# Attention of a two-layer decoder: smaller score banks, more max banks, value product per two key tiles, bands of the max pass on VectorE

### Which function is being tuned?

```python
# a0: causal, with a bias by distance
scores = q @ k.T + rel[:, clip(i - j, 0, 128)]      # 2048 x 2048
scores = where(i >= j, scores, -inf)
# x0: cross-attention, additive mask      # 2048 x 1601
scores = q @ k.T / 4 + mask * -1e9
# a1: causal                                       # 2048 x 2048
scores = where(i >= j, q @ k.T * 0.25, -inf)
# x1: cross-attention, keys left out by a mask     # 2048 x 1601
scores = where(padding_mask, q @ k.T, -inf)
out = softmax(scores) @ v
```

### What was edited?

In the function for attention, with what belongs to it elsewhere:

- Score buffers are two banks of 512 queries in place of two of 1024. The exponential is one ScalarE instruction per 512.
- The ring of the max pass has 5 banks in place of 3.
- The v product is taken for two key tiles in a row (in x0 for one), from probs buffers of two tiles.
- In the cross-attentions the short ends of the max pass (65 keys) of up to 7 query tiles share one bank and one VectorE reduction.
- In the causal attentions the key pieces of the max pass are aligned to the diagonal end, TensorE adds no band there, and VectorE adds it (f32, read back to front) and takes the maximum in one tensor_tensor_reduce.
- In the exp pass of a0 the three band matmuls cover both blocks at once (256 columns) where these lie in one bank.
- The max units stand after each score step, and the v product in the middle of a group's steps.

```diff
     def chunks(kt):
-        return [(max(lo, first_q(kt)), hi) for lo, hi in cols_of(T, CHUNK) if hi > first_q(kt)]
+        return [(max(lo, first_q(kt)), hi) for lo, hi in cols_of(T) if hi > first_q(kt)]
...
+    GROUPS = [list(range(kt, min(kt + group, KT))) for kt in range(0, KT, group)]
...
+    def key_pieces(i):
+
+        n = (i + 1) * P
+        return [(max(hi - BANK, 0), hi) for hi in range(n, 0, -BANK)]
+
+    UNITS = []
+    if causal:
+        UNITS = [("keys", i, c, lo, hi) for i in range(NT) for c, (lo, hi) in enumerate(key_pieces(i))]
+    else:
+        whole, rest = nk // BANK, nk % BANK
+        at_once = BANK // rest
+        for i0 in range(0, NT, at_once):
+            tiles = range(i0, min(i0 + at_once, NT))
+            UNITS += [("keys", i, c, c * BANK, (c + 1) * BANK) for i in tiles for c in range(whole)]
+            UNITS.append(("rest", tiles, whole, whole * BANK, nk))
...
-    SWITCH = 5 if causal else 9
+    SWITCH = 4 if causal else 8
...
+        for g, kts in enumerate(GROUPS):
+            steps = range(FIRST_OF[kts[0]], FIRST_OF[kts[-1] + 1])
+            for n in steps:
                 events.append(("score", n))
+                if n in LATE and k + 1 < H:
+                    events += [("unit", 1, u) for u in LATE[n]]
+                if n in EARLY and k + 2 < H:
+                    events += [("unit", 2, u) for u in EARLY[n]]
+                if n == steps[len(steps) // 2]:
+                    if g > 0:
+                        events.append(("v", 0, g - 1))
+                    elif k > 0:
+                        events.append(("v", 1, NG - 1))
...
-    RING = 3
+    RING = 5
+    BANKS = 2
...
-        probs = [m.sb(f"probs{b}", [P, T]) for b in range(2)]
+        probs = [[m.sb(f"probs{b}_{n}", [P, T]) for n in range(group)] for b in range(2)]
...
-        scores = [m.ps(f"scores{b}", [P, CHUNK]) for b in range(2)]
+        scores = [m.ps(f"scores{b}", [P, BANK]) for b in range(BANKS)]
...
+                    if mode == "rel":
+                        end = min((kt + 2) * P, T)
+                        if lo < end:
+                            x0, x1 = max(lo, kt * P), min(hi, end)
+                            for t in range(PARTS):
+                                last = pe.matmul(bank[0:rows, x0 - base:x1 - base], flip[:, :],
+                                                 band_e[b][:, t, x0 - kt * P:x1 - kt * P], start=False,
+                                                 stop=True, skip_group_check=True)
...
-                    dve.tensor_reduce(max_part[:, i, c:c + 1], bank[:, 0:hi - lo], op=ALU.max,
-                                      axis=AX.X).then_inc(emptied, 1)
+                    if kind == "rest":
+                        tiles = bank[:, 0:len(at) * w].rearrange("q (i k) -> q i k", k=w)
+                        dve.tensor_reduce(max_part[:, at[0]:at[-1] + 1, c], tiles, op=ALU.max,
+                                          axis=AX.X).then_inc(emptied, 1)
+                    elif causal and hi == (at + 1) * P:
+                        band = band_m[b if mode == "rel" else 0]
+                        if not isinstance(slot, int):
+                            dve.sem_inc(passed, 1)
+                        dve.tensor_tensor_reduce(summed_sb[at_bank][:, 0:w], bank[:, 0:w], back_to_front(band, w), 1.0,
+                                                 -3.0e38, ALU.add, ALU.max,
+                                                 max_part[:, at, c:c + 1]).then_inc(emptied, 1)
+                    else:
+                        dve.tensor_reduce(max_part[:, at, c:c + 1], bank[:, 0:w], op=ALU.max,
+                                          axis=AX.X).then_inc(emptied, 1)
...
-            attention(nc, "x0a", TC, "mask", q_dram, kx_dram, v_sb, o_tok, eye, mask_sb=mask_sb,
-                      mask_flag=flag[0:1, 0:1], neg_eye=neg_eye, ident_bf=eye_bf)
+            attention(nc, "x0a", TC, "mask", q_dram, kx_dram, v_sb, o_tok, eye, mask_sb=mask_sb,
+                      mask_flag=flag[0:1, 0:1], neg_eye=neg_eye, ident_bf=eye_bf, group=1)
```

More of the change, by code:

```diff
@@ L277, in attention @@
     FIRST_OF = [min(n for n, s in enumerate(STEPS) if s[0] == kt) for kt in range(KT)] + [NC]
-    UNITS = [(i, c, lo, hi) for i in range(NT)
-             for c, (lo, hi) in enumerate(cols_of((i + 1) * P if causal else nk))]
+    GROUPS = [list(range(kt, min(kt + group, KT))) for kt in range(0, KT, group)]
+    NG = len(GROUPS)
+    def key_pieces(i):
[11 more added lines that the diff above has]
+            UNITS.append(("rest", tiles, whole, whole * BANK, nk))
@@ L280, in attention @@
     NU = len(UNITS)
-    SWITCH = 5 if causal else 9
+    SWITCH = 4 if causal else 8
     TURN = SWITCH + 2
-    weight = [T - first_q(kt) for kt in range(KT)]
-    split = NU - int(round(NU * sum(weight[:SWITCH]) / sum(weight)))
+    width = [hi - lo for _, (lo, hi) in STEPS]
+    late_steps, early_steps = range(FIRST_OF[SWITCH]), range(FIRST_OF[SWITCH], NC)
+    split = NU - int(round(NU * sum(width[n] for n in late_steps) / sum(width)))
     def shared_out(units, steps):
-        total, given, at, out = sum(weight[s] for s in steps), 0, 0, {}
-        for s in steps:
-            given += weight[s]
+        total, given, at, out = sum(width[n] for n in steps), 0, 0, {}
+        for n in steps:
+            given += width[n]
@@ L292, in shared_out @@
             end = round(len(units) * given / total)
-            out[s] = units[at:end]
+            out[n] = units[at:end]
             at = end
         return out
-    LATE = shared_out(list(range(split, NU)), range(SWITCH))
-    EARLY = shared_out(list(range(split)), range(SWITCH, KT))
+    LATE = shared_out(list(range(split, NU)), late_steps)
+    EARLY = shared_out(list(range(split)), early_steps)
     def plan(k):
         events = []
[L307 to L321, removed]
-                events.append(("score", n))
[L323 to L329, removed]
@@ new lines, in plan @@
+        for g, kts in enumerate(GROUPS):
+            steps = range(FIRST_OF[kts[0]], FIRST_OF[kts[-1] + 1])
+            for n in steps:
+                events.append(("score", n))
+                if n in LATE and k + 1 < H:
[7 more added lines that the diff above has]
+                        events.append(("v", 1, NG - 1))
+            if 2 in kts and k > 0:
@@ L330, in plan @@
                 events.append(("out", 1))
-            if kt == TURN and k + 1 < H:
+            if TURN in kts and k + 1 < H:
                 events.append(("max", 1))
         return events
-    RING = 3
+    RING = 5
+    BANKS = 2
     PER_HEAD = NU + 2
-    assert PER_HEAD % RING == 0 and NC % 2 == 0
+    PAD = -2 * PER_HEAD % RING
+    assert 2 * NC % BANKS == 0
     def is_slot(event):
@@ L349, in start_of, with bank_of, freed_by @@
         return START[h] if isinstance(h, int) else (h - 1) * PER_HEAD + START[1]
+    def bank_of(n, k):
+        return (n + PAD * (k // 2)) % RING
+    def freed_by(n, k):
+        first = START[k // 2 * 2] if k > 1 else 0
+        return n - RING + 1 if n - first >= RING or k < 2 else min(n - RING + 1 + PAD, first)
     def maxima_end(h):
@@ L381, in attention @@
             band_e = [m.sb(f"band_e{b}", [P, PARTS, 2 * P], BF16) for b in range(2)]
-            band_m = [m.sb(f"band_m{b}", [P, PARTS, 2 * P], BF16) for b in range(2)]
-        scores = [m.ps(f"scores{b}", [P, CHUNK]) for b in range(2)]
+        if causal:
+            band_m = [m.sb(f"band_m{b}", [P, BANK]) for b in range(2 if mode == "rel" else 1)]
+            summed_sb = [m.sb(f"summed_sb{b}", [P, BANK]) for b in range(RING)]
+        scores = [m.ps(f"scores{b}", [P, BANK]) for b in range(BANKS)]
         ring = [m.ps(f"ring{b}", [P, BANK]) for b in range(RING)]
@@ L405, in attention @@
         denoms = m.sem("denoms")
-        n_consts = 3 + 4 * (mode == "row")
+        n_consts = 3 + 4 * (mode == "row") + 2 * (mode == "rel") + 2 * (mode == "tri")
         def at_least(eng, sem, value):
@@ L487, in _, with unit @@
                     pe.wait_ge(key_in, 64)
-                def unit(u, slot, bank, b, nth, general):
-                    i, c, lo, hi = UNITS[u]
+                def unit(u, slot, free, bank, b, nth, general):
+                    kind, at, c, lo, hi = UNITS[u]
                     if u == 0:
                         pe.wait_ge(max_in[b], 16 * loads * (nth + 1))
[L493 to L508, removed]
+                    at_least(pe, emptied, free)
+                    w = hi - lo
+                    for n, i in enumerate([at] if kind == "keys" else at):
+                        last = pe.matmul(bank[:, n * w:(n + 1) * w], q_max[b][0:rows_m, i * P:(i + 1) * P],
+                                         k_max[b][0:rows_m, lo:hi], start=True, stop=True, skip_group_check=True)
+                        if general:
+                            last = pe.matmul(bank[:, n * w:(n + 1) * w], neg_eye[:, :], mask_sb[:, i, lo:hi],
```

(99 more changed lines are left out.)

80 lines of the change are left out of this document (45 added, 35 removed).

### What did one profiled run look like?

How to read it: one execution, slowest core, us unless ns; L and a number is a source line. 1 busy time by engine, 2 the same in 40 slices (tenths; PEclk the granted TensorE clock), 3 DMA queues, 4 the chain that set the end, 5 groups by cost and what they waited for, 6 DMA issues and landing times. The chain is left out here.

```text
span 3704.2 us, 59676 instructions
## 1 busy us (share of the span) xinstructions
PE 3055.8 (82%) x19374; PEld 1322.7 (36%) x19374; DVE 2349.3 (63%) x4437; ACT 1768.2 (48%) x2170; POOL 252.2 (7%) x505
## 2 busy tenths in 40 slices
PE   4799999956999999858088999987569999998491
PEld 3355555432333333233062333333213233233471
DVE  3666666448888888355736777736678888883202
ACT  3254444522666666615423666662416666665110
POOL 1000000001000000002211000000200000000103
PEclk9899999976999999969587999998769999999696
DMA  2321212052111111100013222210111111110251
GB/s 90 82 55 46 61 43 56 20 195 76 32 31 35 41 31 31 37 0 0 0 44 86 56 57 51 51 40 0 61 38 32 46 31 31 37 32 27 77 167 51
DMA packets 123821, 183.25 MB, mean 49 GB/s; under 512 B 32249, under 2 KB 93213, under 8 KB 123697
## 3 DMA queue, kind: packets, MB, share of 16 engines
q1 hardware_dynamic: 119984, 175.36, 17.2%
q0 software_dynamic: 1536, 4.20, 0.4%
q10 hardware_dynamic: 2176, 2.10, 0.2%
HBM read 148.50 MB, written 32.25 MB: 49 GB/s over the span
## 5 line engine op out<-in xcount | busy, mean ns | idle before, releaser
L653 DVE TENSOR_REDUCE x1a_max_part<-x1a_ring 128x1 f32<-128x512 f32 (+1 forms) x1024 | 524.6, 568 | 110.4 <-PE x1a_ring L505 102.1
L653 DVE TENSOR_REDUCE x0a_max_part<-x0a_ring 128x1 f32<-128x512 f32 (+1 forms) x1024 | 524.4, 568 | 103.8 <-PE x0a_ring L505 95.7
L628 ACT ACTIVATE x1a_probs<-x1a_scores 128x1024 f32<-128x1024 f32 (+1 forms) x416 | 404.7, 1021 | 282.5 <-PE x1a_scores L531 281.0
L628 ACT ACTIVATE x0a_probs<-x0a_scores 128x1024 f32<-128x1024 f32 (+1 forms) x416 | 404.7, 1021 | 266.2 <-PE x0a_scores L531 264.8
L653 DVE TENSOR_REDUCE a0a_max_part<-a0a_ring 128x1 f32<-128x512 f32 (+3 forms) x640 | 371.2, 607 | 209.5 <-PE a0a_ring L508 105.2
L628 ACT ACTIVATE a0a_probs<-a0a_scores 128x1024 f32<-128x1024 f32 (+7 forms) x384 | 294.4, 775 | 338.8 <-PE a0a_scores L531 169.6
L653 DVE TENSOR_REDUCE a1a_max_part<-a1a_ring 128x1 f32<-128x512 f32 (+3 forms) x640 | 360.7, 606 | 96.0 <-PE a1a_ring L505 61.8
L628 ACT ACTIVATE a1a_probs<-a1a_scores 128x1024 f32<-128x1024 f32 (+7 forms) x384 | 293.3, 774 | 209.9 <-PE a1a_scores L531 144.7
L505 PE MATMUL x1a_ring<-x1a_k_max,x1a_q_max 97*128 97x512 bf16 (+1 forms) x1024 | 315.3, 354 | 53.2 <-DMA x1a_k_max<-kx_parts 33.0
L505 PE MATMUL x0a_ring<-x0a_k_max,x0a_q_max 96*128 96x512 bf16 (+1 forms) x1024 | 314.8, 353 | 42.5 <-DMA x0a_k_max<-kx_parts 23.3
L531 PE MATMUL x1a_scores<-x1a_q_exp,x1a_k_exp 100*128 100x512 bf16 (+1 forms) x832 | 249.0, 382 | 16.7 <-DMA x1a_q_exp<-x1a_max_row 14.7
(11 more groups left out here) (371 smaller groups left out, 3602.2 us busy)
## 6 DMA issues: line engine op xcount, KB each, us to landing
e1x_w<-in_L_ffn_W_dram SPq DMA_DIRECT2D x16, 1024.0 KB
x_mask<-in_mask_1x1xSxS_ff_dram SPq DMA_DIRECT2D x4, 3202.0 KB, 21.7
q_parts<-a0s_parts SPq DMA_DIRECT2D x24, 128.0 KB, 1.8
k_parts<-a0s_parts SPq DMA_DIRECT2D x24, 128.0 KB, 1.8
a0a_q_max<-q_parts SPq DMA_DIRECT2D x16, 192.0 KB, 3.0
a0a_q_max<-q_parts SPq DMA_DIRECT2D x48, 64.0 KB, 2.7
a0a_k_max<-k_parts SPq DMA_DIRECT2D x16, 192.0 KB, 3.2
a0a_k_max<-k_parts SPq DMA_DIRECT2D x48, 64.0 KB, 2.9
```

Source lines behind the costliest of these rows:

```text
L628: act.activation(probs[(b * KT + kt) % 2][0:rows, lo:hi], scores[n % 2][0:rows, lo - base:hi - base], ACT.Exp).then_inc(expd, 1)
L653: dve.tensor_reduce(max_part[:, i, c:c + 1], bank[:, 0:hi - lo], op=ALU.max, axis=AX.X).then_inc(emptied, 1)
```

### What were the times without the change?

| | |
|---|---|
| time, median of 3 (range) | 3697.46 us (3694.01 to 3698.16) |
| span of the profiled execution | 3704.2 us |
| PE busy | 3055.8 us (82%) |
| VectorE (DVE) busy | 2349.3 us (63%) |
| ScalarE (ACT) busy | 1768.2 us (48%) |
| GpSimd (POOL) busy | 252.2 us (7%) |
| mean granted TensorE clock | 0.907 |

### Faster or slower?

Change in run time: +0.79%.

The changed kernel takes 3726.59 us (median of 4 runs, 3724.16 to 3731.30) against 3697.81 us before (3694.01 to 3701.82): ratio 1.0079, 95% interval 1.0065 to 1.0093. It is slower by 28.8 us. The span of the profiled execution is 3724.6 us (its own time 3726.47 us), the granted TensorE clock 0.902 on the mean.

The account below looks back on a forecast made before the run. The prediction took TensorE to bound the attentions; from 3697 us it took off some 245 us of gains and added 30 us for ScalarE running dry, about 3480 us, 8 times in 10 between 3390 and 3610.

Parts of the forecast that it names:

- TensorE bounds the attentions.: In a0 TensorE is busy 520 of 520 us, so its work comes off the time nearly whole until its waits grow.
- the charge of 30 us for ScalarE running dry: In the attentions, ScalarE runs dry after some 1.2 us during a v product or pair, then TensorE waits: 30 us added.
- The addition: Summing the gains listed for bands, v product pairs and five max banks in the attentions: together some 245 us.
- Five max banks: Waits for VectorE in the max pass should mostly go: 40 us in each cross-attention and 20 in a1.
- The v products in pairs: Sparing one filling and draining, 0.2 us per pair: about 25 us in each causal attention and 15 in x1.
- The bands: Max-pass band matmuls leave TensorE: 90 us gained in a0, about 15 in a1; VectorE's fused add and maximum costs nothing.
- The strongest way to the other side: ScalarE's loop at 0.8 us per 512 sets the cross-attentions' pace, some 80 us lost each; causal gain 100: about 3760 us.
- The rivals: Follow-up explanations of the loss: ScalarE's fixed cost of more exponentials, the v product pair, or the max pass; no chances given.

### Why was the prediction wrong?

**The main cause.** The change halved the PSUM ahead of ScalarE, from four banks (two buffers of 1024 queries) to two of 512. Two banks hold 1.1 us of ScalarE's work (0.55 us per exponential), and from the last score matmul before a v product to the first behind it TensorE leaves them alone for longer: 1.54 us for a single product, 2.40 for a pair. The halving alone, put into the kernel before, cost 171 us (3871.5 against 3700.3). With three max banks, two score banks more gave the changed kernel 191.5 us (3581.6 against 3773.1), and still 145 us when the two were taken from its five max banks (3581.6 against 3726.6). What else the change brings is a gain once the score banks are four: with three max banks and single v products it takes 3530.1 us, 170 less than before on the same chip.

**The sum, term by term.** From before to the kernel with four score banks of 512 and single v products -170.2 us; pairs there +51.5; four score banks to two +191.5; three max banks to five -46.5. Together +26.3, beside the 28.8 measured; the 2.5 us between is the kernel before in two series of runs (3697.8 and 3700.3). The chain closes because each step starts where the one before ends; each price holds in its own company of banks and products.

**"TensorE bounds the attentions."** This was right for the kernel before, and a0, where TensorE had no gap, gained 56 us. It stopped being true with the change: in x1, 563 of 832 score matmuls waited for ScalarE, against 27 before and 59 with four score banks.

**The step that failed** was the charge of 30 us for ScalarE running dry. The prediction saw the mechanism (two banks hold 1.2 us, a pair of products takes nearly 2) but priced it at about a sixth of the 171 and 191.5 us that it cost. No working stood behind the 30 us: the change has 576 such breaks (208 single products in x0, 112 groups in x1, 128 pairs in each causal attention), so the charge was 0.05 us for each. What a break costs is more than the wait right behind it: after the standstill both banks are empty, TensorE fills them in half a microsecond and then follows ScalarE step for step, 0.55 us where the same steps took 0.44 with four banks. In x1 a pair with its eight steps took 6.20 us, where two single products with theirs, in the kernel with four score banks, took 5.70. x0, with single products, lost more than x1 (35.8 against 29.2 us), which the charge did not foresee.

**The addition.** The gains that the prediction lists (90 and 15 for bands, 25, 25 and 15 for pairs, 40, 40 and 20 for the max banks) add up to 270 us, not to the 245 of its sum. Carried through, that would have moved the forecast to 3457 us, farther from the measured time.

**Five max banks** were to bring 40 us in each cross-attention and 20 in a1. The wait for VectorE did go, in x1 from 274.4 us of weight-load waits, of which some 160 are v products counted as waits, to 34.5; but the waits for ScalarE took its place (17.5 to 246.1 us). Going back to three max banks, with two score banks, changed x0 by nothing, x1 by 3.7 us, a0 by 15.1 and a1 by 28.7. With two score banks the term was next to zero in the cross-attentions, since another buffer that TensorE fills had become the shallow one.

**The v products in pairs** were to spare 0.2 us per pair. At TensorE that was nearly right: a pair of 512 columns holds it for 1.86 us (3100.40 to the next score matmul at 3102.26) where two single ones hold it for 2.00. The Trainium skill, page TensorEngine Tiling (Array Packing), section Key Properties, says that changing the tiling mode drains TensorE. The v products run in four column groups and the scores at full width, so the second product of a pair has no such change ahead of it; the 0.14 us spared agrees with that, but no run here measures a drain by itself. The sign of the whole was not settled by this: pairs gained 22 us with two score banks, against the 65 counted on, and cost 51.5 us with four. There a wait for VectorE came with them, which had three max banks: in x1 157.0 us against 71.6 with single products.

**The bands.** Their matmuls left TensorE, and a0, which had the most of them, is the attention that gained. VectorE did not take them for nothing, as the prediction had it: the fused add and maximum takes 687 ns where the plain one takes 686, but a read of the accumulator of 83 ns follows each, 21.2 us in a0. What the bands alone were worth was not run.

**The strongest way to the other side** named ScalarE's loop as the pace, at 0.8 us a step, with 80 us lost in each cross-attention, and came to 3760 us. That it lies close to the 3726.6 is partly luck: 832 steps of 0.8 us are 666 us, less than the 682 and 683 of before, so its loss does not follow from its rate. Measured, the loop set the pace between two products, at 0.55 us, and the cross-attentions lost 35.8 and 29.2 us. Since the sum held all of this at 30 us, the range around it did not reach 3727 us.

**The rivals.** More exponentials as such are not the cause: with just as many, four score banks are 145 us faster than the changed kernel, and they are 58 us faster than two buffers of 1024 (3581.6 against 3639.9). VectorE is not: x1 also got longer where no maxima are left to take, behind the last max matmul. From the last transposition of the maxima to that of the last output, x1 took 34.0 us before (first and last start in the tile view of the ring),

```profile
L567 PE MATMUL x1a_ring<-g_c,x1a_o_sb x64: 270/272/328, 2800.4 to 3386.5; 128*128 128x128 f32 x64
...
L560 PE MATMUL x1a_ring<-g_c,x1a_max_bf x16: 221/222/266, 2745.8 to 3352.5; 128*128 128x128 bf16 x16
```

and 48.8 us in the changed kernel:

```profile
L569 PE MATMUL x1a_ring<-g_c,x1a_o_sb x64: 270/272/329, 2794.0 to 3407.1; 128*128 128x128 f32 x64
...
L562 PE MATMUL x1a_ring<-g_c,x1a_max_bf x16: 219/219/263, 2735.8 to 3358.3; 128*128 128x128 bf16 x16
```

Part of this is the granted clock, 0.93 in the second stretch and 1.00 in the first. Where both ran at the upper level, a pair with its eight exponentials took 5.90 us in the changed kernel,

```profile
3376.45 1.92 PE L555 MATMUL x1a_o_ps<-x1a_probs,x1a_v_head 128*32 128x512 f32 x16
...
3378.73 4.32 ACT L634 ACTIVATE x1a_probs<-x1a_scores 128x512 f32<-128x512 f32 x8 [1.58 <-PE x1a_scores L519]
...
3382.35 1.92 PE L555 MATMUL x1a_o_ps<-x1a_probs,x1a_v_head 128*32 128x512 f32 x16
```

and 4.72 us in the kernel with four score banks and pairs, which does the same work in the same order there:

```profile
3239.90 1.92 PE L555 MATMUL x1a_o_ps<-x1a_probs,x1a_v_head 128*32 128x512 f32 x16
...
3242.18 4.03 ACT L634 ACTIVATE x1a_probs<-x1a_scores 128x512 f32<-128x512 f32 x8 [0.70 <-PE x1a_scores L519]
...
3244.62 1.92 PE L555 MATMUL x1a_o_ps<-x1a_probs,x1a_v_head 128*32 128x512 f32 x16
```

Its whole stretch took 37.4 us at a granted clock of 1.00. With no maxima to take, the two banks more still took off 1.18 us a pair.

**Open.** a1 has the smallest gain even with four score banks and single products, 500.7 against 506.9 us, though it also lost band matmuls. Why was not tried. The new order of the max units, the shared short ends and the bands were never run one by one.

### What carries over to other kernels?

When one engine fills buffers for two others in a fixed order, the depth that each consumer needs can be estimated as the longest break between two fills, divided by the consumer's time per buffer. Here that is 1.54 us over 0.55 us per exponential, nearly three banks, for a single v product, and 2.40 over 0.55, more than four, for a pair. Two banks were too few for either. Four bridged the single product, and with the pair the kernel was 51.5 us slower. Before banks are moved from one ring to another, price both ends: here the two banks were worth 46.5 us to the max pass and 191.5 us to the exponentials. At equal storage the smaller pieces were faster here, by 58 us, though the order of the matmuls changed with them. A longer uninterrupted block costs where the buffers would have outlasted the shorter one (51.5 us with four score banks); where they outlast neither, fewer and longer breaks were the smaller loss (22 us with two).

### What did the runs show of the hardware?

An exponential of 512 columns has a row of 596 ns, but in the changed kernel eight in a row took 4.40 us, 0.55 us each, and where they came closest, in the kernel with four score banks behind its last max matmul, 4.03 us, 0.50 each. Of 1024 columns two in a row took 1.94 us before:

```profile
2998.22 1.94 ACT L628 ACTIVATE x1a_probs<-x1a_scores 128x1024 f32<-128x1024 f32 x2
```

So cutting them in half costs ScalarE between 0.04 and 0.13 us per 1024 columns (1.01 and 1.10 against 0.97), and yet the kernel with halves was faster at equal storage.

The Trainium skill, page Trainium Kernel Development and Optimization, section Best Practices, says that consistent bubbles can mean that SBUF or PSUM ran out. This trace agrees for TensorE: its waits ahead of the score matmuls of x1 were such bubbles, and with two more score banks they fell from 563 to 59, while the kernel got 145 us faster. ScalarE's standstill around a pair would have misled: it stayed, at 1.94 us against 1.80. The busy share of TensorE gave no hint of the loss: 82% before, 82% in the changed kernel and 82% with four score banks, at spans of 3704.2, 3724.6 and 3582.0 us.
